# Five fixed value groups per block, a hand-ordered late stage, and a shorter group-norm chain in an attention and mixture-of-experts kernel

**Profile.** One profiled execution on the slowest core, in us unless ns is written; L12 is line 12 of the kernel. 1 busy time (PEld: TensorE's weight loads), 2 busy tenths in 40 slices (PEclk: granted clock), 3 DMA queues, 4 the chain that ended last, 5 costly groups with the idle time before them and its releaser, 6 DMA issues.

```text
span 247.1 us, 6315 instructions
## 1 busy us (share of the span) xinstructions
PE 233.5 (94%) x2409; PEld 128.6 (52%) x2410; DVE 197.2 (80%) x422; ACT 176.3 (71%) x364; POOL 45.9 (19%) x84
## 2 busy tenths in 40 slices
PE   7999999999999999999999999998898998889894
PEld 6455464555555555545555555553444885558410
DVE  2799798999999999999999999999003683359673
ACT  2644639898999899989999889989797122329610
POOL 6974079200000020000002200001000000000440
PEclk9999999999999999999999999999999999999999
DMA  4005400162032030350300000000000000000002
GB/s 138 0 27 196 123 5 3 42 218 59 15 88 68 24 89 23 92 197 4 98 4 3 1 4 1 4 4 0 4 1 3 1 0 3 3 0 0 4 0 85
DMA packets 6102, 10.10 MB, mean 41 GB/s; under 512 B 2240, under 2 KB 3840, under 8 KB 5944
## 3 DMA queue, kind: packets, MB, share of 16 engines
q1 hardware_dynamic: 6072, 9.70, 13.1%
HBM read 6.84 MB, written 2.62 MB: 38 GB/s over the span
## 4 chain that ended last, share of the span: by engine, by line
PE 80%; DVE 11%; issue 3%; ACT 2%; DMA 1%; POOL 1%; DVEq 0%; SPq 0%; ACTq 0%; POOLq 0%
PE psum L586 24%; PE psum L491 16%; PE psum L525 16%; DVE half_max L1230 5%; PE psum L624 3%; PE psum L556 2%; PE psum L862 2%; PE psum L455 1%; PE psum L771 1%; PE psum L549 1%; DMA wqk_sb<-in_wqk 1%; PE psum L543 1%; PE psum L467 1%; PE psum L761 1%; PE psum L750 1%
## 5 line engine op out<-in xcount | busy, mean ns | idle before, releaser
L1230 DVE TENSOR_REDUCE half_max<-psum 128x1 f32<-128x512 f32 x256 | 157.1, 682 | 4.4 <-PE psum L491 3.8
L1060 ACT ACTIVATE probs<-psum 128x512 f32<-128x512 f32 x228 | 120.2, 604 | 13.9 <-PE psum L525 11.3
L491 PE MATMUL psum<-kop,qop 64*128 64x512 f32 x256 | 87.2, 440 | 0.3 <-DVE kop L1202 0.2
L525 PE MATMUL psum<-qop,kop 64*128 64x512 f32 x256 | 83.7, 440 | 0.5 <-ACT qop L1065 0.4
L586 PE MATMUL psum<-probs,v_aug 128*32 128x256 f32 (+1 forms) x1296 | 72.6, 340 | 1.0 <-ACT o_sb L1049 1.0
L525 PEld LDWEIGHTS psum<-qop,kop 64*128 64x128 f32 x256 | 39.4, 184 | 21.0 <-ACT probs L1060 10.7
L586 PEld LDWEIGHTS psum<-probs,v_aug 128*32 128x32 f32 x1296 | 32.7, 109 | 33.5 <-issue 21.9
L491 PEld LDWEIGHTS psum<-kop,qop 64*128 64x128 f32 x256 | 40.5, 184 | 16.4 <-DVE half_max L1230 9.2
L972 POOL CAST max_part<-negmax 128x8 fp32r<-128x8 f32 x14 | 2.6, 189 | 98.6 <-issue 85.1
L1056 ACT ACTIVATE probs<-psum 128x1024 f32<-128x1024 f32 x14 | 13.6, 1034 | 1.0 <-PE psum L525 0.9
L1012 POOL TENSOR_TENSOR early<-probs,early 128x512 f32<-128x512 f32 x4 | 5.1, 1272 | 48.4 <-ACT probs L1156 48.3
(11 more groups left out here) (186 smaller groups left out, 193.3 us busy)
## 6 DMA issues: line engine op xcount, KB each, us to landing
parts_scratch<-early SPq DMA_DIRECT2D x4, 512.0 KB, 3.2
qop<-parts_scratch SPq DMA_DIRECT2D x28, 64.0 KB
vt_sb<-in_vt SPq DMA_DIRECT2D x1, 1024.0 KB, 4.8
kop<-parts_scratch SPq DMA_DIRECT2D x14, 64.0 KB
kop<-parts_scratch SPq DMA_DIRECT2D x28, 32.0 KB
x_sb<-in_x SPq DMA_DIRECT2D x2, 256.0 KB, 3.1
q_pair<-in_q_pairs SPq DMA_DIRECT2D x1, 512.0 KB, 3.4
qop<-max_row SPq DMA_DIRECT2D x28, 4.0 KB
```

Source lines behind the costliest of these rows:

```text
L491: last = nc.tensor.matmul(psum[:, m % MAX_BANKS, :], qop[at, b * PP + pp, qh * NH + t * P:qh * NH + (t + 1) * P], kop[at, b * PP + pp, c * ...
L525: last = nc.tensor.matmul(psum[:, bank, :], kop[at, b * PP + pp, mt * P:(mt + 1) * P], qop[at, b * PP + pp, qh * NH:(qh + 1) * NH], start= ...
L1060: last = nc.scalar.activation(probs[:, n % P_RING, h, :], psum[:, bank, :], ACT.Exp, scale=SCALE)
L1230: V.tensor_reduce(half_max[:, i, c, h * HT + t:h * HT + t + 1], psum[:, m % MAX_BANKS, :], AX_X, ALU.max, negate=True).then_inc(S["slot_fr ...
```

**Timings so far.**

- median of 3 runs: 250.0 us (248.63 to 250.01)
- the profiled execution's own time: 248.91 us
- its span: 247.1 us
- PE busy: 233.5 us (94%)
- DVE (VectorE) busy: 197.2 us (80%)
- ACT (ScalarE) busy: 176.3 us (71%)
- POOL (GpSimd) busy: 45.9 us (19%)
- granted TensorE clock: full, over the whole span
- chain that ended last, by engine: PE 80%, DVE 11%, issue 3%, ACT 2%

**Task.**

```python
# 1. softmax attention over the pixels, 8 heads of 8 channels
q, k, v = proj(Wq, bq), proj(Wk, bk), proj(Wv, bv)
attn = softmax(einsum('bhnd,bhmd->bhnm', q, k) * scale)
out = einsum('bhnm,bhmd->bhnd', attn, v) -> Wo, bo
x = group_norm(out, 8 groups) * gn_w + gn_b + x
# 2. four layers of linear attention on the normed tokens, 8 heads each
t = tokens(x)
Z = layernorm(t)
for i in range(4):
    Z = Z + sum_j(einsum(Z, Q_ij, Z) @ (Z @ V_ij.T)) / n / 8
t = t + Z
# 3. mixture of 8 experts, the 2 largest by router
p = softmax(layernorm(t) @ router_w + router_b); top-2, renormed
t = t + sum over the top 2 of p * (x @ expert_w[e] + expert_b[e])
```

**Modification.**

- The maxima take 11 units ahead of the loop and one doubled run, so they run 13 units in front; the wide stage has 12 units instead of 14.
- The groups of values come at five fixed places in each block of 16 pairs of scores (behind pairs 1, 4, 7, 10 and 14) instead of behind every third pair. The places of the small transposes are fixed in the same way.
- The wide stage is written out step by step. The last block's row of maxima reaches the queries through matmuls and two VectorE copies instead of a transpose, a ScalarE copy and a DMA. The outputs of blocks 13 and 14 are divided by VectorE straight from PSUM; VectorE also makes one of the copies of an output that ScalarE made.
- Behind it, the last block's transpose stands in front of the first projection, and VectorE copies channels before it takes statistics.
- In the group norm, the matrices act on the mean and variance directly, the mean is subtracted in PSUM by matmuls, and the shift is added to x in advance, so that one VectorE operation per quarter makes the result. Two runs of spare matmuls (7 and 22) are gone and one goes from 10 to 2.
- The experts' matmuls and the broadcasts of gates alternate in steps of two.

```diff
-PHASE = 3
+GROUP_ENDS = (1, 4, 7, 10, 14)
...
-ROWS_AHEAD = 3
-LEAD = TT + 2
-CATCH_UP = (0, 1)
+ROWS_AT = 10
+OUTPUT_BEHIND = 10
+LEAD = TT + 3
+CATCH_UP = (0,)
...
-NORM_GROUPS = ((0, 5), (5, 10), (10, 13), (13, 14), (14, 15))
+NORM_GROUPS = ((0, 5), (5, 10), (10, 13))
...
-NORM_AFTER = 5
+NORM_AFTER = 6
 LAST = len(BLOCKS) - 1
+LATE = LAST - 2
...
-WIDE_BANKS = (0, 2, 4)
+WIDE_BANKS = (0, 4, 2)
...
         def max_of(v):
 
             blk, k = divmod(v, TT)
-            return blk, k // 2, 1 - k % 2
+            return blk, k // 2, k % 2
...
         def ends_phase(p):
 
-            return p % PHASE == PHASE - 1
...
+            return p % (2 * TT) in GROUP_ENDS
...
-        for p in range(PAIRS_OF * RUNS):
-            wide = p >= WIDE_PAIR
-            if p % PAIRS_OF == PAIRS_OF - 1 if wide else ends_phase(p):
+        for p in range(WIDE_PAIR):
+            if ends_phase(p):
                 block_end = 2 * TT * (goal // (2 * TT) + 1)
-                goal = max(0, min(block_end, 2 * TOGETHER * (p // PAIRS_OF) if wide else p - VALUES_LAG))
+                goal = max(0, min(block_end, p - VALUES_LAG))
                 values_goal[p] = goal
                 if goal == block_end:
                     block_done[goal // (2 * TT) - 1] = p
...
                     max_half(v, c)
                 if v == LEAD - 2:
                     pe.wait_ge(S["parts0_in"], 2 * HALVES)
-                    fill(ST_BANKS[1], 0, True)
-            rows_of_max(0)
-
-            for g in range(RUNS):
+                    fill(ST_BANKS[1])
+                    first_rows(0)
+
+            for g in range(FIRST_WIDE):
                 s = scores_of(g)
...
+                if len(jobs) > 1:
                     max_half(jobs[1], 0)
-                    scores(*s[2])
-                    after_pair(p + 2)
+                scores(*s[2])
+                after_pair(p + 2)
+                if len(jobs) > 1:
                     max_half(jobs[1], 1)
-                    scores(*s[3])
-                    after_pair(p + 3)
...
+                scores(*s[3])
+                after_pair(p + 3)
+                for hf, v in enumerate(jobs[2:]):
+                    pe.wait_ge(S["in_wqk1"], 16)
+                    queries_and_keys(1, hf, st_free(("qk", hf, 0))).then_inc(S["st_full"], 1)
+                    for c in range(HALVES):
+                        max_half(v, c)
+
+            def units(first, end):
+
+                for u in range(first, end):
+                    for h in range(2):
+                        scores(u, h)
+
+            def late_output(blk):
+
+                if blk == LATE:
+                    pe.wait_ge(S["late_row_in"], 2)
                 else:
-                    for u, h in s[:TOGETHER]:
-                        scores(u, h)
-                    if rows_within(g) is not None:
-                        maxima_to_rows(rows_within(g))
-                    for u, h in s[TOGETHER:]:
-                        scores(u, h)
-                    for i in range(PAIRS_OF):
-                        after_pair(p + i)
-
+                    pe.wait_ge(S["late_normed"], blk - LATE)
+                output_to_tokens(blk, WIDE_SMALL).then_inc(S["late_t_full"], 1)
+
+            units(first_wide, first_wide + 2)
+            values_until(2 * (first_wide - 1))
+            units(first_wide + 2, first_wide + 3)
+            values_until(2 * first_wide)
+            pe.wait_ge(S["st_done"], wide_at)
+            rows_of_max(LAST, WIDE_SMALL).then_inc(S["late_rows_full"], 1)
+            units(first_wide + 3, first_wide + 4)
+            values_until(2 * (first_wide + 1))
+            units(first_wide + 4, first_wide + 5)
+            late_output(LATE)
+            values_until(2 * (first_wide + 2))
+            units(first_wide + 5, first_wide + 7)
+            values_until(2 * (first_wide + 3))
+            units(first_wide + 7, first_wide + 8)
+            values_until(2 * (first_wide + 4))
+            units(first_wide + 8, first_wide + 10)
+            values_until(2 * (first_wide + 6))
+            late_output(LATE + 1)
+            units(first_wide + 10, UNITS)
+            values_until(2 * (first_wide + 9))
             attn_to_channels(0)
             values_until(2 * UNITS)
+            output_to_tokens(LAST, ATTN_T_BANKS[1]).then_inc(S["last_full"], 1)
             project(0)
-            output_to_tokens(LAST, ATTN_T_BANKS[1]).then_inc(S["last_full"], 1)
             attn_to_channels(1)
             attn_to_channels(2)
             project(1)
...
-            keep_warm(10, PV_BANK)
+            def column(bank, left, right, start, stop):
+                return nc.tensor.matmul(psum[:, bank, 0:1], left, right, start=start, stop=stop, skip_group_check=True)
+
+            def subtract_mean(i):
+
+                first, end = PIECES[i]
+                n = (end - first) * P
+                nc.tensor.matmul(psum[:, PROJ_BANKS[i], 0:n], ident, neg_mean[:].broadcast_to([P, n]),
+                                 start=False, stop=True, skip_group_check=True).then_inc(S["centred"], 1)
+
+            pe.wait_ge(S["off_avg_ready"], 1)
+            for bank in (4, 0):
+                column(bank, off_avg, cols_sb[:, 1:2], True, False)
+            keep_warm(2, PV_BANK)
             pe.wait_ge(S["mean_ready"], 1)
-            nc.tensor.matmul(psum[:, 4, 0:1], neg_avg, mean_b[:], start=True, stop=True).then_inc(S["mean_full"], 1)
-            keep_warm(7, PV_BANK)
-            pe.wait_ge(S["dev_ready"], 1)
-            nc.tensor.matmul(psum[:, 5, 0:1], avg, dev[:], start=True, stop=True).then_inc(S["var_full"], 1)
-            keep_warm(22, PV_BANK)
+            column(4, off_avg, mv[:, 0:1], False, True).then_inc(S["off_full"], 1)
+            column(0, neg_avg, mv[:, 0:1], False, True).then_inc(S["mean_full"], 1)
+            column(5, avg, mv[:, 1:2], True, False)
+            pe.wait_ge(S["off_sq_ready"], 1)
+            column(5, avg, off_sq[:], False, True).then_inc(S["var_full"], 1)
+            pe.wait_ge(S["neg_mean_ready"], 1)
+            for i in (1, 2, 0):
+                subtract_mean(i)
 
             for n, i in enumerate(LN1_ORDER):
                 pe.wait_ge(S["t1_ready"], n + 1)
...
             broadcasts(0, 4)
             expert_bias(0)
-            broadcasts(4, 6)
-            experts(0)
-            experts(2)
-            broadcasts(6, 10)
-            experts(4)
-            experts(6)
-            broadcasts(10, 14)
-            expert_bias(1)
-            experts(8)
-            experts(10)
-            broadcasts(14, 16)
-            experts(12)
-            experts(14)
+            broadcasts(4, SCALED)
+            for first in range(0, len(MOE), B):
+                if first == len(MOE) // 2:
+                    expert_bias(1)
+                experts(first)
+                broadcasts(first + SCALED, min(first + SCALED + B, len(MOE)))
...
+            act.wait_ge(S["off_full"], 1)
+            nc.scalar.activation(off_sq[:], psum[:, 4, 0:1], ACT.Square).then_inc(S["off_sq_ready"], 1)
...
+            def late_copy(blk):
+
+                dve.wait_ge(S["pv_done"], TT * (blk + 1))
+                dve.wait_ge(S["st_full"], st_index["out_t", blk - 2, 0] + 1)
+                V.tensor_copy(o_sb[:, blk % 2, :], psum[:, PV_BANK, 0:QB]).then_inc(S["o_copied"], 1)
+
+            def divided(blk, bank):
+
+                b, pp, qh = BLOCKS[blk]
+                o = psum[:, bank, 0:QT * P].rearrange("p (t h v) -> p t h v", t=HT, h=2)
+                link(V.reciprocal(rden[:, blk % TOKEN_RING, :, :], o[:, :, :, DH]))
+                return V.tensor_tensor(attn[:, qh * HT:(qh + 1) * HT, b, pp * 2 * DH:(pp + 1) * 2 * DH]
+                                       .rearrange("p t (h d) -> p t h d", h=2), o[:, :, :, 0:DH],
+                                       rden[:, blk % TOKEN_RING, :, :].rearrange("p t (h o) -> p t h o", o=1)
+                                       .broadcast_to([P, HT, 2, DH]), ALU.mult)
+
+            def late_normalize(blk):
+
+                dve.wait_ge(S["late_t_full"], blk - LATE + 1)
+                dve.wait_ge(S["normed"], blk + 1 - TOKEN_RING)
+                divided(blk, WIDE_SMALL).then_inc(S["late_normed"], 1)
+
+            dve.wait_ge(S["late_rows_full"], 1)
+            b, pp, qh = BLOCKS[LAST]
+            for h in range(2):
+                at = HEAD_AT * h + TOP_ROW
+                V.tensor_copy(qop[at:at + SPLIT, b * PP + pp, qh * NH:(qh + 1) * NH],
+                              psum[at:at + SPLIT, WIDE_SMALL, :]).then_inc(S["late_row_in"], 1)
+            late_normalize(LATE)
+            late_copy(LATE + 1)
+            dve.wait_ge(S["rep_full"], len(CHUNKS))
+            dve.wait_ge(S["qk_full"], HALVES)
+            dve.wait_ge(S["v_full"], 2)
+            dve.wait_ge(S["st_full"], st_index["qk", 1, 0] + 1)
+            V.tensor_scalar(x_sb[:], x_sb[:], cols_sb[:, 3:4], None, ALU.add).then_inc(S["x_shifted"], 1)
+            late_normalize(LATE + 1)
...
```

(120 more changed lines are left out.)

19 lines of the change are left out of this document (3 added, 16 removed).

**After the run.** Faster: a run takes 1.5% less time than it did.

| | before | after |
|---|---|---|
| median of 4 | 249.66 us (248.63 to 250.01) | 245.54 us (244.76 to 248.45) |
| ratio | 1 | 0.9845, 95% interval 0.9809 to 0.9881 |
| the profiled execution's own time | 248.91 us | 248.45 us |
| its span | 247.1 us | 246.7 us |
| PE busy | 233.5 us | 236.3 us |

By the ratio the change makes the kernel 1.55% faster, about 3.9 us; the two medians are 4.1 us apart.

The account below looks back on a forecast made before the run. VectorE, through its 256 reductions (157.1 us), was taken to bound the kernel until the maxima end. Gains 1.0 + 2.1 + 1.1 + 0.5 + 0.7 + 0.5 = 5.9 us, less 0.4 us, gave 244.5 us, range 240.5 to 249.0 us.

Parts of the forecast that it names:

- 4.2 of its 5.9 us in the loop and the wide stage: Terms before the tail: 1.0 us from five groups, 2.1 us from fewer wide units, 1.1 us from the wide stage's standstill.
- the five groups win back 1.0 us of VectorE's idle time: Loop: five groups spare TensorE switches between scores and values, winning 1.0 of 4.4 us idle before VectorE's reductions.
- the mechanism that the prediction named for the slower side: Loop: longer group or smaller lead starves VectorE 0.61 us per block, losing 9.8 us; slower by over 1%: chance 0.07.
- two wide units fewer save 2.1 us, if TensorE finds room: Wide stage: two units fewer, each costing one 1.03 us exponential; 2.1 us if TensorE fits them while VectorE limits.
- TensorE stands still for 2.15 us in the wide stage: Wide stage, 180.03 to 182.18 us: TensorE waits behind ScalarE's copy of a block's output; half counted as won, 1.1 us.
- took back 0.4 us: Deduction of 0.4 us from the summed gains for the two row copies that VectorE now makes.
- 0.5 us from the first projection: Behind the attention: the 1.06 us projection leaves the last transpose's front but delays the transposes behind it; 0.5 us gained.
- 0.7 us from the statistics: Behind the attention: two statistics, 0.67 us, leave the front of the channel copy; 0.7 us gained.
- one pass of 0.50 us from the group norm: Group norm: one pass over x of 0.50 us goes, counted as 0.5 us gained.
- for the experts' new order I count nothing: Experts: the new order was given no gain in the forecast.

**Why the prediction was right in its time and wrong in its split.**

The predicted time was 244.5 us, with a range of 240.5 to 249.0 us, and the forecast was faster. The kernel took 245.54 us, a ratio of 0.9845 (0.9809 to 0.9881), about 3.9 us less. **The main cause of the gain is the work behind the softmax attention.** With that part of the change alone the kernel took 246.24 us, a ratio of 0.9891 (0.9874 to 0.9909): 2.7 us of the 3.9 us. With the loop and the late stage alone it took 248.11 us, 0.9977 (0.9947 to 1.0007): 0.6 us, not clear of noise. The prediction had it the other way round: 4.2 of its 5.9 us in the loop and the wide stage, 1.7 us behind them.

- **Predicted: the five groups win back 1.0 us of VectorE's idle time. Found: wrong.** The prediction named VectorE as the bound of the loop. VectorE is busy 88.82 of the 90 us from 60 to 150 us before, but TensorE's modelled busy time is 90.00 us of them, and that row is missing from the prediction; which of the two binds is not settled by the runs. A steady block (from the end of one block of maxima to the next) became longer, 9.96 to 10.07 us. The longer group of values (1.00 us) and the output's transposes behind it (0.37 us) come just where VectorE waits 0.33 us for a new maximum in each block. With only those transposes moved to another group that wait was 0.16 us and a block took 10.00 us. This is the mechanism that the prediction named for the slower side, at about half the size it gave (0.61 us per block). Whether the groups or the shorter lead lengthen the block is open: with the shorter lead and the old groups a block took 10.34 us. The page "VectorE: DVE Perf Modes" of the Trainium skill, in its section "Why PSUM operands drop a tier", says that an fp32 operand in PSUM leaves VectorE no faster mode; no run here tries another operand. The 256 reductions take 157.1 us before and 156.6 us after, 0.61 us each.
- **Predicted: two wide units fewer save 2.1 us, if TensorE finds room. Found: the step that failed most.** The end did become shorter, but the loop paid for it. With the shorter lead alone the kernel took 253.73 us (ratio 1.0186): TensorE waited 4.1 us in 90 us for a block's maxima before it could transpose them, and a block took 10.36 us. With that transpose two pairs later the kernel took 250.58 us, the scores waited 2.9 us for the DMA of the row instead, and a block took 10.34 us. In that run the stretch from the end of block 15 to the last values took 24.54 us instead of 25.48 us: 0.94 us of the 2.1 us. In the whole change, where the places are fixed, both waits are absent.
- **Predicted: TensorE stands still for 2.15 us in the wide stage, half of it is won, 1.1 us. Found: a misreading.** The 2.15 us are a piece of the chain that runs through ScalarE. TensorE was busy 1.65 us of them, and in the whole late stage it was idle for only 1.73 us. The hand-ordered stage did bring those 1.73 us down to 0.11 us, but no gain of its own is shown: with the shorter lead and the old wide stage the stretch from the end of block 15 took 24.54 us, with the hand-ordered stage 24.62 us, and TensorE was busy 22.75 and 24.51 us in it. VectorE's two copies of the last block's row, for which the prediction took back 0.4 us, make a piece of the chain of 1.49 us, but TensorE is busy 1.42 us of it.
- **A term that was missing.** The second doubled run at the start, with its spare matmuls, is gone, and from the first to the third block of maxima the loop alone took 21.62 us instead of 23.20 us. The steady blocks lose 1.49 us; with this start and the shorter end, the last values still end 0.86 us earlier, one traced execution against another.
- **Predicted: 0.5 us from the first projection and 0.7 us from the statistics. Found: too large.** The two together gave 0.32 us (2.83 to 2.51 us from the last values to the second projection). The statistics mostly filled time in which VectorE waited for the transposes anyway: before, the copy starts 0.61 us after the transposes start (190.37 to 190.98 us), in the kernel after 0.42 us (191.02 to 191.44 us), so they cost 0.2 us and not 0.67 us. The projection now delays the transposes behind it: they start 0.21 us after VectorE's division ends, before 0.06 us. And ScalarE's copy of the last output, which the projection had covered, now stands in the chain (188.11 to 188.51 us with the tail alone).
- **Predicted: one pass of 0.50 us from the group norm. Found: right for the pass, too small for the stage.** From the second projection to the first matmul on the result it took 4.96 us instead of 6.24 us, a gain of 1.28 us. The pass is 0.53 us of it. The shift (0.23 us) left VectorE's chain too, and the way from the second projection to ScalarE's root fell from 3.53 to 3.10 us, where the small additions around the mean and most of the spare matmuls are gone; which of these counts was not separated.
- **Predicted: for the experts' new order I count nothing. Found: wrong, 1.08 us.** Before, the chain through the experts goes to VectorE or GpSimd four times, where TensorE waits for scaled operands. With steps of two it goes there once, and the stage takes 12.13 us instead of 13.21 us.

So that the forecast held is in part luck. It allowed any gain from 1.0 to 9.5 us; it expected 5.5 us, and an overestimate in the loop (4.2 us less 0.4 us forecast, about 0.6 us measured) met an underestimate behind it (1.7 us forecast, 2.7 us measured).

**What to carry to other kernels.**

In a loop where several engines are almost equally full, a stage length (here the lead), the grouping and the places of small transposes belong to one setting: the shorter lead alone made a block 0.40 us longer, and the whole set was worth nothing clear. In the serial tail of this kernel the shortened stages came back in full, 2.68 us by stages and 2.7 us measured. There the order in which one engine feeds two others is worth counting even if no engine is busy all the time: look in the chain for each change to a feeding engine and back. Before a moved instruction is counted as saved, look whether it only filled a wait. And before a piece of the chain is counted as a standstill, read the engine's busy time in it: of 2.15 us that looked idle, 1.65 us were work.

**What the hardware showed that was not expected.**

In the profiled execution of the kernel after, TensorE's granted clock fell twice. The page's row of the clock in 40 slices:

```profile
PEclk9999599999999999999999999999999799999999
```

In finer stretches around the second fall (the columns are the stretch, its length, and busy time of PE, PE's weight loads, DVE, ACT and POOL with the number of instructions, then the granted clock, the DMA share and GB/s):

```profile
195.00:196.00 1.00, 1.00 (x3) 0.82 (x4) 0.56 (x5) 0.26 (x1) 0.00 (x0) 0.50 0.00 0
...
198.00:199.00 1.00, 1.00 (x8) 0.72 (x7) 0.52 (x2) 0.08 (x1) 0.00 (x0) 0.91 0.00 0
```

A value of 0.50 is 1.2 GHz, 1.00 is 2.4 GHz. The page "TensorE: Matmul & The Clock Gate" of the Trainium skill names the same two levels in its Part 1, and these rows agree. The first fall, from about 24 to 31 us, lies at the start of the loop. Before the second, TensorE had done matmuls of one column around the group's mean, and the spare matmuls that stood there before were gone. The six matmuls that subtract the mean then took 3.64 us, against 1.98 us with the same tail at the full clock in the run of the tail alone. The run with a group at every third pair has the same fall at the same place: its six took 3.66 us. Of the four traces with the new tail two lost the clock there and two kept it; the four with the old tail and its spare matmuls all kept it. So leaving the spare matmuls out does not lose the clock each time; what decides it was not tried, nor were the spare matmuls put back.
